# A graph cell's adjacency transposed by VectorE in 32-square turns instead of by TensorE

### What does this kernel compute?

```python
hidden = emb[items]                                   # (512, 50, 128)
input_in  = A[:, :, :n] @ (hidden @ w_in.T  + b_in)  + b_iah
input_out = A[:, :, n:] @ (hidden @ w_out.T + b_out) + b_oah
inputs = concatenate([input_in, input_out], axis=2)
gi = inputs @ w_ih.T + b_ih
gh = hidden @ w_hh.T + b_hh
i_r, i_i, i_n = split(gi, 3); h_r, h_i, h_n = split(gh, 3)
r = sigmoid(i_r + h_r);  z = sigmoid(i_i + h_i)
new = tanh(i_n + r * h_n)
out = new + z * (hidden - new)
```

### What does the change do?

A now comes into SBUF in pieces of 25 rows by 25 columns, eight DMAs for a chunk, each piece in a square of 32 by 32 on partitions 0 to 24, 32 to 56, 64 to 88 or 96 to 120. VectorE transposes the squares with one instruction per chunk, from SBUF to SBUF, into a pair of buffers; TensorE's transposes of A, their PSUM bank and ScalarE's copy of them are gone. The items of h lie on the same 25 of each 32 partitions; TensorE transposes h against a permuted identity (`used`), which brings the 100 items of a tile together. On VectorE the row sums stand ahead of t, and the split of u behind p. The row mask `lo_rows` is made on VectorE.

```diff
-    A_rows = A.rearrange("(c g q) i (d j) -> d c (q i) g j", g=CTILES, q=2, d=2)
+    SQ = 32
+    PART = N // 2
+    ROWS = HALF + SQ + PART + 1
+    A_squares = A.rearrange("(c s g) (b i) (d q j) -> c s q i (g b) d j", s=2, g=CTILES, b=2, d=2, q=2)
...
-        A_nat = pair("A_nat", [128, 2, CTILES, HALF])
-        AT = sb("AT", [128, 2, CT // 2])
+        A_sq = pair("A_sq", [128, 2 * CTILES, 2, SQ])
+        AT = pair("AT", [128, 2 * CTILES, 2, SQ])
-        ps_x = bank("ps_x")
...
             def load_A(c, par):
-                for d in range(2):
-                    sp.dma_start(A_nat[par][0:P2, d, :, 0:N],
-                                 A_rows[d, bass.ds(c, 1), :, :, :].rearrange("c p g j -> (c p) g j"))\
-                      .then_inc(A_loaded[par], 16)
+                for s in range(2):
+                    for q in range(2):
+                        at = s * HALF + q * SQ
+                        for d in range(2):
+                            sp.dma_start(A_sq[par][at:at + PART, :, d, 0:PART],
+                                         A_squares[bass.ds(c, 1), s, q, :, :, d, :].rearrange("c i g j -> (c i) g j"))\
+                              .then_inc(A_loaded[par], 16)
...
-                    sp.wait_ge(AT_done, c + 1)
+                    sp.wait_ge(AT_made, c + 1)
                     load_A(c + 2, par)
...
-                act.activation(AT[:, :, :], ps_x[:, 0:CT].rearrange("p (d t) -> p d t", d=2), ACT.Copy)\
-                   .then_inc(A_placed, 1)
-                act.activation(rs_bd[par][:, :], ps_x[:, 0:CT // 2], ACT.Copy).then_inc(rs_placed, 1)
+                act.activation(rs_bd[par][:, :].rearrange("p (g i) -> p g i", i=PART), AT[par][:, :, 0, 0:PART], ACT.Copy)\
+                   .then_inc(rs_placed, 1)
...
-                src = ps_h[:, :].rearrange("p (g s i) -> p g s i", g=CTILES, s=2)[:, :, :, 0:N]
-                dst = hT[par][:, :].rearrange("p (s g i) -> p g s i", s=2, g=CTILES)
+                src = ps_h[:, 0:CT].rearrange("p (g s i) -> p s g i", g=CTILES, s=2)
+                dst = hT[par][:, :].rearrange("p (s g i) -> p s g i", s=2, g=CTILES)
...
+            def turn_A(c, par):
+                dve.wait_ge(rs_put, c + 1)
+                if not (number(c) and c < 2):
+                    dve.wait_ge(agg_done, c - 1)
+                    dve.wait_ge(rs_placed, c - 1)
+                dve.transpose(AT[par][:].rearrange("p g d i -> p (g d i)"), A_sq[par][:].rearrange("p g d j -> p (g d j)"))\
+                   .then_inc(AT_made, 1)
...
             def step(c, m, j):
                     split_h(c + 1, 1 - par)
+                if not (number(c) and c + 2 >= NCH):
+                    put_row_sums(c + 2, k + 1, par)
+                    turn_A(c + 2, par)
                 dve.wait_ge(r_made, c + 1)
                 dve.wait_ge(hn_done, c + 1)
                 dve.scalar_tensor_tensor(out=t_sb[par][:, :], in0=ps_hn[:, 0:CT], scalar=bhn_sb[:, 0:1],
                                          in1=r_sb[par][:, :], op0=ALU.add, op1=ALU.mult).then_inc(t_made, 1)
-                if not (number(c) and c + 2 >= NCH):
-                    put_row_sums(c + 2, k + 1, par)
-                if not (number(c) and c + 1 >= NCH):
-                    split_u(c + 1, 1 - par)
                 dve.wait_ge(in_done, c + 1)
                 dve.wait_ge(t_made, c + 1)
                 dve.tensor_tensor(p_sb[par][:, :], ps_in[:, 0:CT], t_sb[par][:, :], ALU.add).then_inc(p_made, 1)
+                if not (number(c) and c + 1 >= NCH):
+                    split_u(c + 1, 1 - par)
...
-            def transpose_A(c, k, par):
-                for Q in range(2):
-                    for d in range(2):
-                        last = pe.transpose(ps_x[:, at:at + P2], ...)
...
-                    last = pe.transpose(ps_h[:, t * 128:t * 128 + ROWS], h_nat[j][0:ROWS, t, :],
-                                        ident[0:ROWS, 0:ROWS])
+                    last = pe.transpose(ps_h[:, t * P2:t * P2 + ROWS], h_nat[j][0:ROWS, t, :], used[0:ROWS, 0:ROWS])
...
-                        last = pe.matmul(u[:, :, g, :], h_nat[j][rows, g, :], AT[rows, :, g * N:g * N + N],
-                                         start=True, stop=True)
+                        u = ps_u[:, s, 0:CT].rearrange("p (d g b i) -> p g d b i", d=2, g=CTILES, b=2)
+                        A_of = AT[par][rows, 2 * g:2 * g + 2, :, 0:PART].rearrange("p b d i -> p d b i")
+                        last = pe.matmul(u[:, g], h_nat[j][rows, g, :], A_of, start=True, stop=True)
...
                 if more:
-                    transpose_A(c + 1, k + par, 1 - par)
                     transpose_h(c + 1, m + (j + 1) // RING, (j + 1) % RING)
```

More of the change, by code:

```diff
@@ L38, in gnn_cell_kernel @@
     HALF = 64
-    ROWS = HALF + N
+    SQ = 32
+    PART = N // 2
+    ROWS = HALF + SQ + PART + 1
     P2 = 2 * N
@@ L44, in gnn_cell_kernel @@
     RS = 3
-    ONES = N + 2 * RS
-    A_rows = A.rearrange("(c g q) i (d j) -> d c (q i) g j", g=CTILES, q=2, d=2)
-    SQ = 32
+    ONES = PART + 2 * RS
+    A_squares = A.rearrange("(c s g) (b i) (d q j) -> c s q i (g b) d j", s=2, g=CTILES, b=2, d=2, q=2)
     NB = 2 * CT // SQ
     out_pairs = out.rearrange("(k b) i f -> k (b i) f", b=2 * CB).rearrange("k (tb t) (hq h) -> k hq t tb h", t=SQ, h=SQ)
-    items_rows = items.rearrange("(Q s q) i -> Q s q i", s=2, q=2)
+    items_rows = items.rearrange("(c b) i -> c (b i)", b=CB)
     ctx = ExitStack()
@@ L75, in gnn_cell_kernel @@
         ident = sb("ident", [128, 128])
+        used = sb("used", [128, 128])
         w_in_sb = sb("w_in_sb", [128, H])
@@ L94, in gnn_cell_kernel @@
         warm = sb("warm", [128, 1])
-        items_sb = sb("items_sb", [128, 2, 2, N], i32)
-        items_f = sb("items_f", [128, 2, 2, HALF])
-        items_neg = sb("items_neg", [128, 2, 2, HALF])
+        items_sb = sb("items_sb", [NCH, CT], i32)
+        items_f = sb("items_f", [NCH, CTILES, 4, SQ])
+        items_neg = sb("items_neg", [NCH, CT])
         idx_all = sb("idx_all", [128, B // 2], u32)
-        A_nat = pair("A_nat", [128, 2, CTILES, HALF])
-        rs = pair("rs", [128, CTILES, 2])
+        A_sq = pair("A_sq", [128, 2 * CTILES, 2, SQ])
+        rs = pair("rs", [128, 2 * CTILES, 2])
         h_nat = [sb(f"h_nat{j}", [128, CTILES, H]) for j in range(RING)]
-        AT = sb("AT", [128, 2, CT // 2])
+        AT = pair("AT", [128, 2 * CTILES, 2, SQ])
         rs_bd = pair("rs_bd", [128, CT // 2], fp32r)
@@ L138, in gnn_cell_kernel @@
         ident_made = sem("ident_made")
+        used_made = sem("used_made")
         weights_in = sem("weights_in")
@@ L151, in gnn_cell_kernel @@
         C_hi_made = sem("C_hi_made")
-        lo_rows_step = sem("lo_rows_step")
         b_rows_made = sem("b_rows_made")
@@ L163, in gnn_cell_kernel @@
         rs_put = sem("rs_put")
-        AT_done = sem("AT_done")
+        AT_made = sem("AT_made")
         hT_done = sem("hT_done")
@@ L173, in gnn_cell_kernel @@
         outT_done = sem("outT_done")
-        A_placed = sem("A_placed")
         rs_placed = sem("rs_placed")
@@ L207, in _ @@
         def _(sp):
-            sp.dma_start(items_sb[:, :, :, :], items_rows).then_inc(items_in, 16)
+            sp.dma_start(items_sb[:, :], items_rows).then_inc(items_in, 16)
             def load_A(c, par):
-                for d in range(2):
-                    sp.dma_start(A_nat[par][0:P2, d, :, 0:N],
-                                 A_rows[d, bass.ds(c, 1), :, :, :].rearrange("c p g j -> (c p) g j"))\
-                      .then_inc(A_loaded[par], 16)
+                for s in range(2):
[5 more added lines that the diff above has]
+                              .then_inc(A_loaded[par], 16)
             def load_column(at, b):
@@ L221, in _ @@
             load_column(b_sb[:, 1:2], b_out)
+            sp.wait_ge(A_zeroed, 1)
             load_A(0, 0)
@@ L261, in _ @@
             last.then_inc(h_zeroed, 1)
[L263 to L268, removed]
             pool.wait_ge(idx_made, 1)
@@ L299, in _, with place_rows @@
             act.activation(C_hi[:, 2, :], ps_hn[:, 0:G * H], ACT.Copy).then_inc(C_hi_made, 1)
[L300 to L304, removed]
-                act.activation(AT[:, :, :], ps_x[:, 0:CT].rearrange("p (d t) -> p d t", d=2), ACT.Copy)\
-                   .then_inc(A_placed, 1)
+            def place_rows(c, par):
+                act.wait_ge(AT_made, c + 1)
                 if not (number(c) and c < 2):
                     act.wait_ge(z_done, c - 1)
-                act.activation(rs_bd[par][:, :], ps_x[:, 0:CT // 2], ACT.Copy).then_inc(rs_placed, 1)
+                act.activation(rs_bd[par][:, :].rearrange("p (g i) -> p g i", i=PART), AT[par][:, :, 0, 0:PART], ACT.Copy)\
+                   .then_inc(rs_placed, 1)
             def copy_h(c, par):
@@ L328, in split_u @@
                 act.activation(dst, src, ACT.Copy).then_inc(u_hi_made, 1)
-            place_A(0, 0)
+            place_rows(0, 0)
             act.wait_ge(C_done, 1)
@@ L343, in step @@
```

(87 more changed lines are left out.)

### Where does the old version spend its time?

How to read it: one execution, slowest core, us unless ns; L and a number is a source line. 1 busy time by engine, 2 the same in 40 slices (tenths; PEclk the granted TensorE clock), 3 DMA queues, 4 the chain that set the end, 5 groups by cost and what they waited for, 6 DMA issues and landing times.

```text
span 494.3 us, 11365 instructions
## 1 busy us (share of the span) xinstructions
PE 478.4 (97%) x3669; PEld 447.4 (91%) x3669; DVE 385.0 (78%) x761; ACT 208.2 (42%) x456; POOL 260.8 (53%) x273
## 2 busy tenths in 40 slices
PE   4899999999999999999999999999999999999994
PEld 3599999999999999999999999999999999999993
DVE  3568878778788777887877878877788787787874
ACT  2234444443443544444444344354444444434441
POOL 6777655565464564655556546555545555654000
PEclk9899999999999999999999999999999999999999
DMA  5226543445543345544344554334445334555211
GB/s 113 60 53 97 91 74 66 72 86 85 89 76 68 64 82 84 88 90 68 66 70 85 85 90 74 71 64 81 86 86 88 67 70 69 86 86 89 48 33 34
DMA packets 167091, 37.51 MB, mean 76 GB/s; under 512 B 161827, under 2 KB 162981, under 8 KB 167077
## 3 DMA queue, kind: packets, MB, share of 16 engines
q1 hardware_dynamic: 157796, 23.47, 27.7%
q0 software_dynamic: 8192, 13.15, 15.5%
q10 hardware_dynamic: 1088, 0.72, 0.5%
HBM read 27.85 MB, written 13.11 MB: 83 GB/s over the span
## 4 chain that ended last, share of the span: by engine, by line
PE 96%; DMA 1%; DVE 1%; ACT 0%; ACTq 0%; issue 0%; DVEq 0%
PE ps_r L586 22%; PE ps_z L586 21%; PE ps_in L586 17%; PE ps_u L575 10%; PE ps_hn L586 7%; PE ps_r L593 5%; PE ps_h L562 5%; PE ps_x L549 4%; PE ps_z L593 2%; PE ps_in L593 1%; DMA w_hh_sb<-in_L_rec_w_hh_dram 1%; PE ps_in L536 0%; PE ps_r L599 0%; PE ps_z L600 0%; DVE oT L509 0%; DVE u_lo L458 0%
## 5 line engine op out<-in xcount | busy, mean ns | idle before, releaser
L280 POOL DMA_INDIRECT h_nat<-in_L_rec_emb_dram,idx_all x256 | 257.1, 1004 | 192.2 <-PE ps_u L575 126.2
L357 ACT ACTIVATE n_sb<-p_sb 128x400 f32<-128x400 f32 x64 | 34.4, 538 | 142.0 <-DVE p_sb L489 142.0
L350 ACT ACTIVATE r_sb<-ps_r 128x400 f32<-128x400 f32 x64 | 32.4, 506 | 124.3 <-PE ps_r L593 124.3
L575 PE MATMUL ps_u<-AT,h_nat 64*128 64x100 f32 x1024 | 73.9, 270 | 0.0
L480 DVE SCALAR_TENSOR_TENSOR t_sb<-ps_hn,bhn_sb,r_sb 128x400 f32<-128x400 f32 x64 | 40.6, 634 | 38.9 <-ACT r_sb L350 37.8
L575 PEld LDWEIGHTS ps_u<-AT,h_nat 64*128 64x128 f32 x1024 | 68.8, 188 | 0.1
L492 DVE TENSOR_TENSOR d_sb<-hT,n_sb 128x400 f32<-128x400 f32 x64 | 36.8, 575 | 38.7 <-ACT n_sb L357 38.7
L458 DVE TENSOR_TENSOR u_lo<-ps_u,u_hi 128x800 fp32r<-128x800 f32 x64 | 62.9, 982 | 0.5 <-ACT u_hi L328 0.4
L328 ACT ACTIVATE u_hi<-ps_u 128x800 fp32r<-128x800 f32 x64 | 53.5, 835 | 0.6 <-PE ps_u L575 0.6
L586 PE MATMUL ps_in<-u_hi,C_hi 128*128 128x400 f32 x128 | 50.8, 397 | 0.0
L586 PE MATMUL ps_r<-u_hi,C_hi 128*128 128x400 f32 x128 | 44.4, 347 | 1.3 <-DVE v_rows L470 1.3
(11 more groups left out here) (100 smaller groups left out, 1108.9 us busy)
## 6 DMA issues: line engine op xcount, KB each, us to landing
out_dram<-oT SPq DMA_DIRECT2D x128, 100.0 KB
A_nat<-in_r_A_dram SPq DMA_DIRECT2D x128, 78.1 KB
h_nat<-in_L_rec_emb_dram,idx_all POOLq DMA_INDIRECT x256, 3.0
w_ih_sb<-in_L_rec_w_ih_dram ACTq DMA_DIRECT2D x1, 384.0 KB, 3.5
w_hh_sb<-in_L_rec_w_hh_dram ACTq DMA_DIRECT2D x1, 192.0 KB, 5.0
items_sb<-in_r_items_dram SPq DMA_DIRECT2D x1, 100.0 KB, 2.2
w_in_sb<-in_L_rec_w_in_dram ACTq DMA_DIRECT2D x1, 64.0 KB, 3.4
w_out_sb<-in_L_rec_w_out_dram ACTq DMA_DIRECT2D x1, 64.0 KB, 3.5
```

Source lines behind the costliest of these rows:

```text
L280: pool.indirect_dma_start(out=h_nat[j][:, t, :], out_offset=None, in_=emb, in_offset=bass.IndirectOffsetOnAxis(ap=idx_all[:, at:at + 1], a ...
L350: act.activation(r_sb[par][:, :], ps_r[:, 0:CT], ACT.Sigmoid).then_inc(r_made, 1)
L357: act.activation(n_sb[par][:, :], p_sb[par][:, :], ACT.Tanh).then_inc(n_made, 1)
L575: last = pe.matmul(u[:, :, g, :], h_nat[j][rows, g, :], AT[rows, :, g * N:g * N + N], start=True, stop=True)
```

### How long did it take before?

| | before |
|---|---|
| time, median of 3 runs | 496.25 us (496.21 to 496.26) |
| the profiled execution | 496.19 us, span 494.3 us |
| TensorE busy, share of the span | 478.4 us, 97% |
| VectorE busy | 385.0 us, 78% |
| ScalarE busy | 208.2 us, 42% |
| share of TensorE in the chain that ended last | 96% |
| DMA packets, and those under 512 B | 167,091 and 161,827 |
| the queue of SyncE (q1): packets, share of 16 engines | 157,796 and 27.7% |
| the load of the items, from issue to landing | 2.2 us |

### What happened to the run time?

The edit cost 12.1% of the run time.

The change makes the kernel slower: 555.94 us (median of 4 runs, 552.87 to 558.95) against 496.23 us before, a ratio of 1.1211 with a 95% interval of 1.1139 to 1.1283.

A forecast was written before the change was run, and what follows sets the result against it. The prediction took a loop of stores, loads and VectorE's work, 14.3 us for two chunks against 14.6, as the bound: 32 x 0.3 = 9.6 us gained gives 487 us, 486 with slightly quicker issues; range 474 to 510.

The forecast's parts named there:

- TensorE is relieved by 0.35 us a chunk: On TensorE: taking away the four transposes of A saves 0.35 us a chunk, 22.4 us over 64 chunks; alone 474 us.
- The turn fits into VectorE's period: On VectorE: transposing A's squares, 512 columns, takes 0.6 to 0.7 us and still fits into the period, but barely.
- The loading closes a loop: On SyncE's one queue: eight loads per chunk stand behind the stores, making a loop of 14.3 us for two chunks.
- The loop's length: Output transpose to loads landed, then 6.5 us of VectorE: 14.3 us for two chunks, between TensorE's 13.9 and the present 14.6.
- The way to slower: At 0.55 us an issue, or loads landing a microsecond later: loop 15.3 us, kernel 519 us; chance of slower 0.30.
- Later biases at the start: At the kernel's start: biases arriving later add perhaps 1 us, taken to lie within the forecast.

### Why was the prediction wrong?

The main cause of the slowdown is a loop through SyncE's program order. Every second chunk SyncE waits for VectorE's output transpose, issues four stores, and only then the eight loads of A for a later chunk; VectorE needs that A early in its next step, and its next output transpose comes behind it. This loop takes 16.3 us for two chunks, where TensorE needed 14.5 before. With the stores moved behind those loads alone, the same kernel takes 482.64 us instead of 555.94; with only VectorE's row sums and turn moved to a place between d and e, and SyncE's program left alone, it takes 485.77.

Point by point:

- **TensorE is relieved by 0.35 us a chunk, 22.4 us in all.** Right as far as it goes, but not what set the end. With the loop open (the stores moved) the two chunks take 14.00 instead of 14.52 us, 31 x 0.52 = 16 us less; the expected 0.70 for a pair isn't quite reached, since VectorE then has no idle time left (its work follows without a break for 14.0 us a pair).
- **The turn fits into VectorE's period, at 0.6 to 0.7 us.** Right: it took 0.71 us, and 0.63 from its start to the next instruction. More work on VectorE isn't what cost the time: with the loop open the kernel has the same work and is 13 us faster than before.
- **The loading closes a loop through stores, loads and the output transpose, and the longest of the loops sets the pace.** Right, and it is the mechanism that decided the outcome.
- **The loop's length: 14.3 us, below the old 14.6.** This is the step that failed. The forecast summed the end of the output transpose, four stores, eight loads and VectorE's work up to the next output transpose. From the end of the output transpose to the landing of the last load I put 7.8 us; the trace has 9.7 on average, and 9.9 in the pair that begins at 240.57 us. Four stores took 2.2 us as forecast. The eight loads were priced at 0.42 us each, from two loads at the start of the kernel before, and 1.8 us to land: 5.2 us. Measured in that pair, from 243.14 to 250.47, they took 7.3: their starts lay 0.67 us apart on average, one issue held for 1.33 us, and the last needed 2.65 us to the row sums. Over the pairs it is 4.7 us from the first to the last issue and 2.45 from there. VectorE's part was put at 6.5 and took 6.7 on average, in part because t and p, which now follow each other directly, lie 0.69 us apart where another instruction had overlapped t before (6.9 in that pair, where a cast of the row sums took 0.43 us instead of 0.19). So of the excess of some 2 us a pair about nine tenths is loading. 2.0 x 32 = 65 us turns the 486 I gave into 551; the measured time is 556.
- **The way to slower was named at 519 us, with a chance of 0.30.** It used 0.55 us an issue or a microsecond more of landing, but not both with VectorE's extra, and the range ended at 510. A forecast whose loop lay 0.3 us under the old period had no room for an error of 2 us in a term that was read off two issues at the start.
- **Later biases at the start cost perhaps 1 us.** A little low: the first bias rows are issued at 12.58 instead of 6.74 us, behind sixteen loads instead of four, and TensorE's first gate product on u starts 4.4 us later (25.53 instead of 21.09); by the first output transpose 1.5 us of that are left (40.58 instead of 39.05).

A better price for the loads stood in the profile before. In mid-run the kernel before issues four loads in 2.03 to 2.35 us, 0.51 to 0.59 each (fewer loads of twice the packets, but behind the same stores):

```profile
232.41 2.03 SPq L212 DMA_DIRECT2D A_nat<-in_r_A_dram  x4
246.98 2.35 SPq L212 DMA_DIRECT2D A_nat<-in_r_A_dram  x4
```

With these in place of 0.42 the same sum gives a loop of 15.0 to 15.6 us and, as an estimate, 509 to 529 us: the forecast would have been slower, not faster.

What the cutting of the loads costs depends on where they are needed. The kernel before with its two loads cut into eight of 25 partitions takes 495.41 us, no different from before: loads with 100 packets of 200 B went out at 0.45 us each, and VectorE asks for them 8.6 us after the output transpose, without a wait. In the changed kernel VectorE, with the row sums ahead of t, has reached them at 247.85 us, 7.3 us after the output transpose (it then waited 2.62 us):

```profile
247.28 0.57 DVE L469 TENSOR_TENSOR hT_lo<-hT,hT_hi 128x400 fp32r<-128x400 f32 x1
250.47 0.57 DVE L419 TENSOR_REDUCE rs<-A_sq 128x16 f32<-128x400 f32 x1 [2.62 <-DMA A_sq<-in_r_A_dram]
```

So it's the slower loads, their place behind the stores and the earlier demand together. Loading 32 rows instead of 25 brings 12 us of the 60 back (544.27 us); moving the stores brings all of it and the gain besides.

The Trainium skill (DMA: Bandwidth & Descriptors, Anatomy of one DMA) gives a fixed cost of about 2.0 us for a DMA issued by GpSimd; that is another path than SyncE's. SyncE's last load took 2.65 us from issue to row sums in the pair from 240.57 us on and 2.45 on average; the seven issues ahead of it cost more, 4.7 us.

### What carries over to other kernels?

Where loads and stores share one program order, a store that waits for a result puts every load behind it on the path of that result: add up the loop from result to store to load to the next result, and place the loads ahead of the store. Price a row of DMA issues from a row of the same kind in mid-run, not from the first ones at the start, and where two loops come out within a few per cent, take a range that lets either win. When work is moved on an in-order engine, look at both sides: what it now waits for, and who waits for it.

### What did the runs show of the hardware that was not expected?

The same instruction of SyncE varied much: an issue of a load of A took 0.26 us at least, 0.276 in the median and 1.84 at most in the changed kernel, and in the pair from 240.57 us on the starts of loads were never less than 0.45 us apart. Of its 512 loads (25 rows, 200 packets of 100 B) 118 took over 0.5 us to issue. With 32 rows to a load (256 packets of 100 B) 40 did, the longest 1.61 us; with eight loads of 25 rows and 100 packets of 200 B in the kernel before 6 did, the median was 0.265 and the longest 0.79 us. So neither rows nor packets sort the long issues by themselves; what held them up, no view of the profile names.

Long issues didn't decide the time either. With VectorE's row sums and turn between d and e, 132 of the 512 loads took over 0.5 us to issue, the longest 2.34 us, and the kernel took 485.77 us: the loads were needed later.
